# One-hots for the next chunk made one unit later, source places turned two units later, in a graph-network kernel

### Which function is being tuned?

```python
h = jnp.maximum(_layernorm(x, axis=-1), 0.0)
# layer 0, with edge_index = (src, dst) = (past, future)
x_past, x_future = h[past], h[future]
fwd_in = jnp.concatenate([x_future, x_past, edge_attr], axis=1)
flow_fwd = _mlp(fwd_in, W1f, b1f, W2f, b2f)          # 80 -> 64 -> 32, relu after both
fwd_agg = jax.ops.segment_sum(flow_fwd, future, num_segments=x.shape[0])
bwd_in = jnp.concatenate([x_past, x_future, edge_attr], axis=1)
flow_bwd = _mlp(bwd_in, W1b, b1b, W2b, b2b)
bwd_agg = jax.ops.segment_sum(flow_bwd, past, num_segments=x.shape[0])
x = x + _mlp(jnp.concatenate([fwd_agg, bwd_agg], axis=1), W1n, b1n, W2n, b2n)
# layers 1 to 3: a weighted sum over edges, a plain sum, and two graph convolutions
```

### Which lines change?

`owners` for the next chunk ran, on VectorE, in the same unit as the earlier chunk's `place`. It now runs in the unit behind that, unless the next chunk's slot is the very next unit. `indices` stays in unit 17 of a span; the turn of the source places on TensorE and its copy on ScalarE go from unit 17 to unit 19, and the store of the rows from unit 18 to unit 20. The five reloads of broadcast rows for the next span went out one per unit in units 20 to 24; now three go out in unit 22 and one each in units 23 and 24. The first span keeps its turn where it was. No instruction is added or removed.

```diff
--- before.py
+++ after.py
@@ -498,6 +498,10 @@
                 def index_at(self):
                     return UNITS - 4 if self.first else UNITS - 8
 
+                @property
+                def turn_at(self):
+                    return self.index_at if self.first else self.index_at + 2
+
                 def at(self, m):
                     return m if self.first else first_chunk(self.j) + m
 
@@ -533,7 +537,7 @@
 
                 def owners_at(self, u):
                     now = self.order()
-                    return [(z, m) for (earlier, _, _), (_, z, m) in zip(now, now[1:]) if earlier == u]
+                    return [(z, m) for (earlier, _, _), (at, z, m) in zip(now, now[1:]) if (earlier if at == earlier + 1 else earlier + 1) == u]
 
                 def loads_at(self, u):
                     now = self.order()
@@ -647,15 +651,17 @@
                             if u == z.load_at:
                                 all_sent(after)
                                 load_rec(after)
-                            if u == z.index_at + 1:
+                            if u == z.turn_at + 1:
                                 keep_rows(after)
                             if z.first and u == UNITS - 2:
                                 rows_kept(after)
                                 for n in range(ROW_BUFFERS):
                                     load_src(after, n)
-                            elif not z.first and u >= UNITS - ROW_BUFFERS:
-                                if u == UNITS - ROW_BUFFERS:
+                            elif not z.first and u >= UNITS - 3:
+                                if u == UNITS - 3:
                                     rows_kept(after)
+                                    for n in range(ROW_BUFFERS - 3):
+                                        load_src(after, n)
                                 load_src(after, u - (UNITS - ROW_BUFFERS))
 
                     zero_span, one_span = Span(0), Span(1)
@@ -982,7 +988,7 @@
                             for which, m in z.chunks_at(u):
                                 if m < which.chunks:
                                     copy_near(which, m)
-                            if not z.last and u == z.index_at:
+                            if not z.last and u == z.turn_at:
                                 copy_turned(after)
                             if u == 1 and not z.first:
                                 copy_node(z.before())
```

### Where does the old version spend its time?

How to read it: one execution, slowest core, us unless ns; L and a number is a source line. 1 busy time by engine, 2 the same in 40 slices (tenths; PEclk the granted TensorE clock), 3 DMA queues, 4 the chain that set the end, 5 groups by cost and what they waited for, 6 DMA issues and landing times. The chain is left out here.

```text
span 10070.8 us, 292595 instructions
## 1 busy us (share of the span) xinstructions
PE 8515.4 (85%) x92591; PEld 7079.1 (70%) x92591; DVE 6896.9 (68%) x17283; ACT 4452.2 (44%) x10911; POOL 3180.3 (32%) x3133
## 2 busy tenths in 40 slices
PE   1999999999999999999999995577777599698797
PEld 0777777777777777777777773466666599697697
DVE  6888888888888888888888883799999400201100
ACT  0666666666666666666666672122222000000000
POOL 1655555555555555555555540000000000000000
PEclk9999999999999999999999996799999899898799
DMA  5666666666665666566656651233333488685586
GB/s 146 168 167 167 167 164 173 166 164 164 166 166 162 175 164 169 162 167 168 171 164 165 169 137 41 88 115 113 113 114 110 155 295 272 220 295 185 174 295 235
DMA packets 1216587, 1704.02 MB, mean 169 GB/s; under 512 B 397357, under 2 KB 931869, under 8 KB 1212702
## 3 DMA queue, kind: packets, MB, share of 16 engines
q1 hardware_dynamic: 959896, 1472.75, 49.6%
q10 hardware_dynamic: 155458, 135.01, 5.2%
q0 software_dynamic: 100000, 81.80, 2.7%
HBM read 1272.19 MB, written 416.81 MB: 168 GB/s over the span
## 5 line engine op out<-in xcount | busy, mean ns | idle before, releaser
L696 POOL DMA_INDIRECT records<-raw,to_row x3125 | 3179.4, 1017 | 2742.2 <-DVE to_row L745 1885.8
L944 ACT ACTIVATE counted<-p_count 128x512 fp8e4<-128x512 f32 x2401 | 1371.1, 616 | 248.3 <-PE p_count L1110 244.0
L1110 PE MATMUL p_count<-parts,from_hot 128*128 128x256 bf16 x4802 | 1343.7, 280 | 141.3 <-DVE parts L814 131.4
L1092 PE MATMUL p_flow<-w,hidden 128*128 128x64 f32 x9604 | 1379.9, 288 | 69.8 <-ACT hidden L897 17.4
L1092 PEld LDWEIGHTS p_flow<-w,hidden 128*128 128x128 f32 x9604 | 1209.0, 197 | 251.7 <-ACT hidden L897 150.2
L1115 PE MATMUL p_fwd<-parts 128*96 128x272 bf16 x4802 | 1368.3, 286 | 0.0
L1083 PE MATMUL p_hidden<-tall,w_stack 80*128 80x512 f32 (+1 forms) x2450 | 1284.5, 606 | 30.7 <-issue 30.7
L824 DVE TENSOR_TENSOR total<-p_bwd,total 128x388 f32<-128x388 f32 x1225 | 673.4, 550 | 681.7 <-PE p_fwd L1115 644.5
L1114 PE MATMUL p_bwd<-parts,from_hot 128*128 128x113 bf16 x4802 | 1048.9, 218 | 0.1
L1076 PEld LDWEIGHTS p_tall<-identity,rec 128*80 128x80 f32 x4802 | 558.3, 120 | 693.3 <-issue 686.0
L897 ACT ACTIVATE hidden<-p_hidden,b 128x512 f32<-128x512 f32 x1225 | 831.2, 679 | 421.7 <-PE p_hidden L1083 420.1
(11 more groups left out here) (222 smaller groups left out, 14870.5 us busy)
## 6 DMA issues: line engine op xcount, KB each, us to landing
dst_row<-in_dst SPq DMA_DIRECT2D x625, 320.0 KB
l_piece<-counts SPq DMA_DIRECT2D x343, 476.0 KB
l3a_piece<-counts SPq DMA_DIRECT2D x343, 476.0 KB, 4.4
l3b_piece<-counts SPq DMA_DIRECT2D x343, 476.0 KB, 4.4
counts<-counted SPq DMA_DIRECT2D x1176, 136.0 KB
l_src_row<-src_rows SPq DMA_DIRECT2D x343, 448.0 KB, 3.9
src_row<-src_rows SPq DMA_DIRECT2D x1176, 128.0 KB
rec<-records SPq DMA_DIRECT2D x49, 2550.0 KB
```

Of the source, the lines that this page charges most:

```text
L696: nc.gpsimd.indirect_dma_start(out=records[z.k], out_offset=bass.IndirectOffsetOnAxis(ap=to_row[z.k][:, m, t:t + 1], axis=0), in_=raw[r][: ...
L944: nc.scalar.activation(counted[r][:, 2 * n:2 * n + 2, 0:MAIN], p_count[n][:, :].rearrange("p (b w) -> p b w", b=2), ACT.Copy, saturate=Tru ...
L1092: last = nc.tensor.matmul(p_flow[:, i * 2 * D:(i + 1) * 2 * D], hidden[q][:, i * P:(i + 1) * P], w2[:, :], start=False, stop=i == cells_in ...
L1110: counting = nc.tensor.matmul(p_count[i // 2][:, (i % 2) * MAIN:(i % 2 + 1) * MAIN], from_hot[q][:, i, :], parts[q][:, i, 0:MAIN], start=T ...
```

### What were the times without the change?

| | |
|---|---|
| median of 3 runs | 10066.76 us (10056.87 to 10070.54) |
| the profiled execution | 10072.63 us, span 10070.8 us |
| TensorE matmul busy | 8515.4 us, 85% |
| VectorE busy | 6896.9 us, 68% |
| ScalarE busy | 4452.2 us, 44% |
| GpSimd busy | 3180.3 us, 32% |

### What was expected?

The prediction took TensorE to set the pace, losing time to VectorE. It summed 149 + 131 - 38 = 242 us at most, took 15 us off for newly showing waits, and forecast 9840 us, range 9795 to 9925.

### What happened to the run time?

The edit saved 4.8% of the run time.

| | before | after |
|---|---|---|
| median | 10065.64 us | 9577.94 us |
| ratio, 95% interval | | 0.9518, 0.9501 to 0.9534 |
| span of the profiled execution | 10070.8 us | 9573.7 us |
| pass, first to last second-layer matmul | 5882 us | 5383 us |
| the launch behind the pass | 3968 us | 3970 us |

What follows compares the result with a forecast made beforehand.

Steps and rivals of the forecast that it cites:

- TensorE sets the pace and loses time to VectorE in two places: In the pass, TensorE matmuls busy 926 us in 1000, VectorE 853; time lost at the turn and behind a chunk's unit.
- The levelling: Odd units: moving 0.80 us of one-hots into VectorE's idle time should remove most of 131.4 us of split-part waits.
- 15 for caution: 15 us taken off the gain for TensorE waits that show only once the others are gone.
- The 38 us charged for units 17 and 24: Two waits per span stay or are new, in units 17 and 24: estimated 0.4 us each, 48 spans, about 38 us.
- The turn: TensorE waits for VectorE's indices in the turn's unit, 3.1 us in each of 48 spans; the whole 149 us should go.
- A clock below 0.96 would take more: Risk on TensorE in the pass: a granted clock under 0.96 would take more off the gain; no size given.
- The reload that comes late: First reload, unit 22 for use in 23: missing by 6 us per span loses 290 us, about 10115 us; slower 0.05.

### Why was the prediction wrong: right causes, both sized too small?

The prediction said 9840 us, range 9795 to 9925; the change measured 9577.94 us from 10065.64, a ratio of 0.9518. The direction and both causes were right. The main cause of the measured gain is the levelling of VectorE's work: with only the one-hots of the next chunk moved the kernel took 9761.56 us, 312 us less than the 10073.96 us of the kernel before beside it. The second is the pause at the turn of the source places: with only the turn moved it took 9875.64 us, 198 us less. Together they took off 488 us.

**TensorE sets the pace and loses time to VectorE in two places.** Right. Its matmuls were busy 926 us in 1000 before and 975 after, and its waits for the source places and for the split parts fell from 172.2 and 131.4 us to 31.1 and 14.3 us.

**The levelling, VectorE's one-hots for the next chunk made one unit later: 131 us of waits, less 38 that stay, less 15 for caution, 78 us in all.** This is the step that failed; it measured 312 us alone and 298 us on top of the moved turn (9875.64 to 9577.94). With the moved turn as the base, the traces account for it so:

- The waits to remove were not 131 us. In the kernel before, the pause at the turn let VectorE catch up, and that hid the waits of the next odd units. With the turn alone moved there were 493 waits of 164.2 us, and the whole change left 38 of 14.3 us: 150 us. The waits for the source one-hots fell too, from 30.6 to 8.5 us: 22 us.
- A wait costs more than its row says. TensorE's timeline of the kernel before, a unit with a wait and one without:

```profile
3062.98 0.46 PE L1064 MATMUL p_tall<-hp,src_hot 128*128 128x32 bf16 x12
...
3063.74 0.28 PE L1110 MATMUL p_count<-parts,from_hot 128*128 128x256 bf16 x1 [0.30 <-DVE parts L814]
...
3067.96 0.46 PE L1064 MATMUL p_tall<-hp,src_hot 128*128 128x32 bf16 x12
3068.26 0.27 PE L1110 MATMUL p_count<-parts,from_hot 128*128 128x256 bf16 x1
```

  With no wait the counting matmul starts 0.30 us after the look-up group, inside its modelled end; with the wait it starts 0.76 us after. The row says 0.30 us, the loss is 0.46. Over the pass most odd units with a wait took 5.18 us and those without 4.71, 0.47 us, against 0.33 in the rows: 0.14 us more for each of 455 waits, 64 us. The Trainium skill, Perfetto Trace Analysis, "Summary: the profiler window per engine type", says that TensorE's reported end is an estimate; the two starts above agree with that.
- TensorE ran 191 us of the pass at half clock with the turn alone moved and 130 us with the whole change: an estimated 30 us, half of the difference.
- The 38 us charged for units 17 and 24 did not come. In unit 17 VectorE ran from its indices into the one-hots and into the next unit with no idle time, and the interval behind, from unit 18, took 4.00 us instead of 3.95. The interval from unit 24 went from 4.25 to 4.15 us. At most 14.3 us of waits for the split parts are left. That VectorE falls behind in one unit cost next to nothing here, as it had the split done before TensorE asked for it.

The first three make 266 of the 292 us between the two profiled executions; the last 26 us were not tracked down.

**The turn: 3.1 us for each of 48 spans, 149 us.** Also too small: 198 us with the one-hots as they were, 184 us with them moved. The pause was read rightly as a wait (47 of 3.1 us; the 48th, 4.4 us, lies in the first span, whose turn is not moved), but what it does to the clock was put at nothing. Behind it TensorE ran at a granted clock of 0.50, its lower level of 1.2 GHz, from 3092 to 3098 us: the second layer took 1.97 us instead of 1.10. That the clock did this, and not the order of the engines, is shown by adding work: seven needless float matmuls in the pause of the kernel before kept the clock at 1.00, the second layer took 1.10 us, and the launch went from 10081.92 to 9997.42 us. That the pause alone did it, and not where the turn and its copy stand, is shown by putting the wait back into the changed kernel and nothing else: 110 us of waiting made the changed kernel 184 us slower. Against that, taking the pause away gave 33 us of waits back in the odd units (131.4 to 164.2 us). The Trainium skill, TensorE: Matmul & The Clock Gate, "HAM oscillation — how this bites in real kernels", describes the same pattern with waits for a DMA: after each wait the next matmuls start at half clock. The trace agrees for these waits for VectorE.

**A clock below 0.96 would take more.** The forecast looked at the clock as a risk only. The granted clock rose from 0.96 to 0.99, because what pulled it down was the pauses that the change removes.

**The reload that comes late.** It did not come. The forecast feared that the rows, stored two units later, would be back too late for the source one-hots. VectorE waited for them 15.4 us in the whole launch, against 10.1 before, and TensorE's waits for the source one-hots fell from 30.1 to 8.5 us.

### What carries over to other kernels?

When an engine sets the pace at high load, price a wait of it by start-to-start distances of a unit with and one without it, not by the idle time in the row; on TensorE look also at the granted clock behind the wait. Where two engines run in step, a long pause hides short waits behind it: run each half of such a change alone before its share is read from a trace. A test that adds instructions has to be read stage by stage, as stages behind it may change too.

### What was unexpected of the hardware?

- Needless work made the kernel faster: seven float matmuls of 128x256 ahead of the turn in 47 of the 49 spans, 84 us off 10082 us.
- Adding instructions to one pass can slow a later one whose code is the same. With 27 bf16 matmuls added per span the launch behind the pass took 4071 us instead of 3968, and TensorE stood 126.3 us, in 42 waits of 3 us, waiting for nothing that the profile shows; with seven float matmuls nothing of that was seen (3968 us), and with five, beside moved one-hots, it was there again (4080 us, 132.1 us in 41 waits). The waits come mostly in pairs, a pair every 65 us, which is about one turn of that pass's loop over two spans, and behind the pass the stretches at half clock went from 892 to 1056 and 1086 us. Why is not known; the number of added instructions alone doesn't explain it.
- Pauses of 3.1 us were followed by half clock in all 47 spans, and pauses of about 2.3 us still in 39 of 47.
